# Moving the gate projection z and its Silu from the head of a pass to the end of the attention one pass earlier

## The chip, the cores and the metric

The kernel runs on one core of a Trainium2 chip. The metric is the device time of one launch in microseconds (us). Engines are called PE (TensorE), DVE (VectorE), ACT (ScalarE), POOL (GpSimd) and SP (SyncE, the DMA queue).

## The reference

Sixteen sequences of 512 tokens with 256 features pass through two layers. Each layer is an adaptive layer norm, a mixer, a second adaptive layer norm and a feed-forward. Layer 0 has causal attention with 16 heads and a ternary feed-forward of 1024 hidden units. Layer 1 has a selective scan and a linear layer quantised in blocks. What the change touches is in the selective scan:

```python
xz = x @ W_in                      # 256 -> 2 * 512
xp, z = jnp.split(xz, 2, axis=-1)
...                                # delta, B, C from xp; y = scan over 16 states
y = y + D[None, None, :] * xp
y = y * jax.nn.silu(z)             # the gate
return y @ W_out
```

## The kernel before

Activations lie with features on the partitions and 512 tokens along the free dimension, so a 512-wide vector is `IM` = 4 tiles of 128x512. The work is a software pipeline over sequences. Pass `b` runs for sequence `b` the attention of layer 0 (flag `att`) and its feed-forward (`ffn`), for sequence `b-1` the first half of layer 1 (`pre`: norm, projections, and the scan's states 0 to 11), and for sequence `b-2` the rest of layer 1 (`fin`: states 12 to 15, called "tail", the gate, the output projection and the quantised layer). 14 steady passes (b = 2 to 15, two loop turns of seven) have all flags. Pass 1 has no `fin`. Pass 16 has only `fin` and `pre`, and pass 17 only `fin`.

Each engine runs its own instruction list in order, written out by hand in `tensor_pass`, `scalar_pass`, `vector_pass` and `gpsimd_pass`. Semaphores join them, and `since(signal, n)` is the count that a signal has when its n-th event of this pass is over. So an instruction that waits holds up all that stands behind it on its engine.

A pass has three stretches that matter here:

- the head: attention scores and their softmax for the first head groups ("quads") on all engines, with the tail states of the scan between them. `gate_in(m)` (L1019) makes z tile m on PE from `h3`, the normed input that the pass before left in SBUF. `gate_silu(m)` (L1547) turns it into `z_s`. Since `pre_affine` (L250) overwrites `h3`, it waits until all four z tiles are made, and `in_proj` (L1031) waits for `pre_affine`.
- the end of attention: last row sums (L1168), `turn_sums(3)` (L1175), `att_proj` (L1184), residual, then the norm of the feed-forward: `ffn_mean` (L218), `ffn_centre` (DVE L230), square (ACT L239), `ffn_var` (L224), `ffn_rstd` (ACT L243, L245), `ffn_scale` (DVE L234), `ffn_affine` (ACT L1430), `split_h` (POOL L686). Between these stand `fin_cols` (ACT L1635), `fin_ff` (PE L1091) and the first steps of the scan's state 2: `spread` (PE L897, the state's B or C row on all partitions, in PSUM banks 0 and 1), `copy_b` (ACT L1412), `times_b` (DVE L1920), `decay` (ACT L1388, into banks 2 and 3), `scan` (DVE L1931), `times_c` (DVE L1940).
- the feed-forward: `up(0)` to `up(7)` and `mid(0)` to `mid(17)` on PE (all L942), beside the states 2 to 11 of the scan on DVE and POOL. `up(n)` from n = 2 waits for `gate_up(n-2)` (DVE L1955), and `gate_up(n)` waits for `up_gate(n)` (ACT L1438, the Silu of the feed-forward).

The order on DVE around the change is `ffn_scale, times_b(2,0), ff_add(0), scan(2,0), times_b(2,1), ff_add(1), times_c(2,0), gate_up(0), scan(2,1), gate_up(1)`. [...] The head works with the natural-log and exponential table, so the Silus of z need a load ahead of them (`L1547 ACT_TABLE_LOAD`) and one back after them (`L1549`). The feed-forward loads the Silu table again (`L1438 ACT_TABLE_LOAD`).

Of the kernel before, what the change touches and what calls it, by code (L numbers as in the profile page):

```python
# [12 lines left out]
ACT = mybir.ActivationFunctionType  # L13
AX = mybir.AxisListType

P = 128
D = 256
DC = D // P
T = 512
# [28 lines left out]
def build(nc, a, y_fm, x2_store=None):  # L48
    B = a["x_fm"].shape[0] - 1
    ctx = ExitStack()  # L50
    with ctx:
# [3 lines left out]
        def sem(name):  # L55
            s = ctx.enter_context(nc.semaphore(name))
            sems.append(s)
            return s
# [63 lines left out]
        def part(at, *dims):  # L122
            n = int(np.prod(dims))
            v = room[:, at - REST:at - REST + n] if at >= REST else kept[:, at:at + n]
            if len(dims) == 1:
                return v
            names = "abcd"[:len(dims)]
            kw = {names[i]: dims[i] for i in range(1, len(dims))}
            return v.rearrange(f"p ({' '.join(names)}) -> p {' '.join(names)}", **kw)
# [11 lines left out]
        row_max = part(REST + 11264, 2, TT, P)  # L141
        o_sb = part(REST + 12288, QUADS, T)
        qk_sq = part(REST + 18432, 2, T)
        qk_rs = [part(REST + at, 2, T)[:, i, :] for at in (16384, 14336) for i in range(2)]
        next_log = part(REST + 16384, T)
        o_rep = part(REST + 14336, TT, P)
        o_rec = part(REST + 14336 + TT * P, TT * 4)

# [16 lines left out]
        def bank(i):  # L165
            return ps[:, i, :]
# [36 lines left out]
        b_by_pool, b_copied = sem("b_by_pool"), sem("b_copied")  # L203
        tail_copied, tail_by_pool, head_copied, head_by_pool = (
            sem(n) for n in ("tail_copied", "tail_by_pool", "head_copied", "head_by_pool"))
        z_done, z_ready, gated, out_done, out_added = (sem(n) for n in ("z_done", "z_ready", "gated", "out_done", "out_added"))
        tok_done, tok_copied, quantised, back_done, back_copied, ff_done, ff_added, out_ready, rotated = (
            sem(n) for n in ("tok_done", "tok_copied", "quantised", "back_done", "back_copied", "ff_done", "ff_added", "out_ready", "rotated"))

# [282 lines left out]
        def each(flag, n, *signals):  # L492
            for x in signals:
                per_pass[x.num] = (flag, n)
# [31 lines left out]
        each("fin", TAIL, tail_copied)  # L526
        each("fin", 2 * TAIL, tail_u, tail_by_pool)
        each("fin", IM * TAIL, tail_a, tail_scanned, tail_y, tail_acc)
        each("fin", IM, z_done, z_ready, gated)
        each("fin", DC, out_done, out_added, tok_done, tok_copied, back_done, back_copied, ff_done, ff_added, out_ready)  # L530
        each("fin", 2 * QN, quantised)
        each("fin", 16, stored)
# [80 lines left out]
        def gpsimd_pass(pool, p):  # L613
# [104 lines left out]

            def gate_out(h):
                if fin:  # L720
                    pool.wait_ge(z_ready, since(z_ready, IM))
                    pool.wait_ge(tail_acc, since(tail_acc, IM * (TAIL - 1) + 2 * h + 2))
                    pool.tensor_tensor(pair_of(acc, h), pair_of(acc, h), pair_of(z_s, h), ALU.mult).then_inc(gated, 2)

# [113 lines left out]
        def tensor_pass(pe, p):  # L838
# [61 lines left out]
            def ffn_mean():  # L900
                if ffn:
                    pe.wait_ge(att_added, since(att_added, DC))
                    pe_mean(pe, xa, k_ffn, 4)

            def ffn_var():
                if ffn:
                    pe_var(pe, k_ffn, 4)
# [102 lines left out]
                    mm.then_inc(v_done, 1)  # L1010

            def gate_in(m):
                if fin:
                    if m >= 2:
                        pe.wait_ge(z_ready, since(z_ready, m - 1))
                    elif pre:
                        pe.wait_ge((ln_cent, ln_norm)[m], k_pre.number)
                    for c in range(DC):
                        mm = pe.matmul(bank((FB, FA)[m % 2]), win[:, c, DI + m * P:DI + (m + 1) * P], h3[:, c, :], start=(c == 0),  # L1019
                                       stop=(c == DC - 1))  # L1020
                    mm.then_inc(z_done, 1)

            def in_proj(m):
                if pre:
                    pe.wait_ge(ln_out, k_pre.outs + DC)
                    if m >= 2:
                        pe.wait_ge(xp_copied, since(xp_copied, m - 1))
                    elif fin:
                        pe.wait_ge(z_ready, since(z_ready, 3 + m))
                    for c in range(DC):  # L1030
                        mm = pe.matmul(bank((FB, FA)[m % 2]), win[:, c, m * P:(m + 1) * P], h3[:, c, :], start=(c == 0), stop=(c == DC - 1))  # L1031
                    mm.then_inc(xp_done, 1)
# [54 lines left out]
            def fin_ff(m):  # L1087
                if fin:
                    pe.wait_ge(back_copied, since(back_copied, 2))
                    for c in range(DC):  # L1090
                        mm = pe.matmul(bank((FA, FB)[m]), wdq[:, c, m * P:(m + 1) * P], xd_t[:, c, :], start=(c == 0), stop=(c == DC - 1))  # L1091
                    mm.then_inc(ff_done, 1)
# [78 lines left out]
            def turn_sums(quad):  # L1171
                if att:
                    pe.wait_ge(o_spread, since(o_spread, quad + 1))
                    for i in range(TT):
                        mm = pe.transpose(bank(4)[:, i * P:(i + 1) * P], o_rep[:, i, :], ident[:, :])  # L1175
                    mm.then_inc(o_turned, 1)

            def att_proj(quad):
                if att:
                    if quad == 0:  # L1180
                        pe.wait_ge(exp_done, since(exp_done, 3 * QUADS))
                    pe.wait_ge(o_normed, since(o_normed, quad + 1))
                    for m in range(DC):
                        mm = pe.matmul(bank(m), wu[:, quad, m * P:(m + 1) * P], o_sb[:, quad, :], start=(quad == 0), stop=(quad == QUADS - 1))  # L1184
                        if quad == QUADS - 1:
                            mm.then_inc(att_out, 1)
# [19 lines left out]
            scores(1, 0)  # L1206
            pre_var()
            scores_turned(0, 0)
            gate_in(0)
            tail_spread(1, 1)  # L1210
            scores(1, 1)
            gate_in(1)
            gate_in(2)
            tail_spread(0, 2)
            gate_in(3)
            scores_turned(0, 1)
            tail_spread(1, 2)
            in_proj(0)
# [58 lines left out]
            values(3, 2)  # L1277
            row_sums(3)
            att_proj(1)
            turn_sums(3)  # L1280
            att_proj(2)
            att_proj(3)
            fin_back(0)
            fin_back(1)
            ffn_mean()
            spread(0, 2)
            ffn_var()
            fin_ff(0)
            spread(1, 2)
            fin_ff(1)  # L1290
            up(0)
            up(1)
            up(2)
# [44 lines left out]
        def scalar_pass(act, p):  # L1338
# [39 lines left out]
            def decay(n, h):  # L1378
                if pre:
                    for m in (2 * h, 2 * h + 1):  # L1380
                        s = at_of(n, m)
                        if s >= 2:
                            act.wait_ge(scanned, since(scanned, s - 1))
                        else:
                            act.wait_ge(dt_ready, since(dt_ready, 1))
                            if att:
                                act.wait_ge(exp_done, since(exp_done, 3 * QUADS))
                        act.activation(bank(2 + m % 2), dt[:, m, :], ACT.Identity, bias=1.0,  # L1388
                                       scale=a_neg[:, m, n:n + 1]).then_inc(a_ready, 1)

# [102 lines left out]

            def pre_affine():
                if pre:
                    if fin:
                        act.wait_ge(z_done, since(z_done, IM))
                    act.wait_ge(mod_ready, since(mod_ready, 2 * att + pre + 2 * fin))
                    act_affine(act, h3, k_pre, m1, CA, SA)

# [32 lines left out]
            def copy_v(half):  # L1533
                if att:
# [2 lines left out]
                    act.activation(v_pad[:, 2 * half:2 * half + 2, :, 0:HS], bank(4).rearrange("p (t h d) -> p t h d", t=2, d=HS),  # L1537
                                   ACT.Copy).then_inc(v_copied, 1)

            def gate_silu(m):  # L1540
                if fin:
                    act.wait_ge(z_done, since(z_done, m + 1))
                    act.wait_ge(quantised, since(quantised, 0))
                    if att:
                        act.wait_ge(ver_even, since(ver_even, 2))
                        act.wait_ge(ver_odd, since(ver_odd, 2))
                    act.activation(z_s[:, m, :], bank((FB, FA)[m % 2]), ACT.Silu).then_inc(z_ready, 1)  # L1547
                    if m == IM - 1:
                        act.preload_act_table_set(LN_EXP)  # L1549

            def copy_xp(m):
# [122 lines left out]
            pre_rstd()  # L1674
            exp_probs(0, 0)
            split(7, 8, 9)
            gate_silu(0)
            tail_decay(2, 0, 1, 2, 3)
            gate_silu(1)
            gate_silu(2)  # L1680
            copy_tail(2)
            pre_affine()
            gate_silu(3)
            exp_probs(0, 1)
            split(10)
            copy_xp(0)
# [47 lines left out]
            fin_rows(1)  # L1734
            exp_probs(3, 2)
            copy_out(3)
            decay(2, 0)
            ffn_square()
            fin_cols()
            copy_b(2)  # L1740
            ffn_rstd()
            ffn_affine()
            up_gate(0)
            decay(2, 1)
            fin_bias(0)
# [66 lines left out]
        def vector_pass(dve, p):  # L1812
# [346 lines left out]
            ffn_scale()  # L2159
            times_b(2, 0)  # L2160
            ff_add(0)
            scan(2, 0)
            times_b(2, 1)
            ff_add(1)
            times_c(2, 0)
            gate_up(0)
            scan(2, 1)
# [206 lines left out]
```

## Time and profile before

| | |
|---|---|
| median of 3 runs | 4182.8 us (4182.35 to 4186.44) |
| the profiled execution | 4179.75 us, span 4178.0 us, mean granted TensorE clock 0.933 |
| busy over the span | PE 85%, DVE 80%, POOL 66%, ACT 60% |
| a steady pass | 234 to 236 us, of which some 93 us feed-forward |

In the profile a row of the timeline merges neighbouring instructions of one line: it gives the start, the busy time, the engine, line, operation and shapes, the count, and in brackets how long the engine sat idle before it and what ended that. An f32 matmul of 128x512 is recorded as two instructions. [...]

### The profile page before, as it was taken

To read this page: it belongs to the slowest core of one execution; us is meant where nothing else is said; L and a number is where in the kernel's file an instruction comes from. 1 tells how busy PE (TensorE), PEld (TensorE's weight loads), DVE (VectorE), ACT (ScalarE), POOL (GpSimd) and SP (SyncE) were. 2 spreads that over 40 slices of the span, in tenths; PEclk is the share of its full clock that TensorE was granted. 3 is DMA by queue.
4 is the path that set the end of the run, shared out by engine and by line. 5 is a ranking of instruction groups with operands and counts; after the bars stand their busy time and mean duration, and the time that the engine had idled before them with its cause. 6 is when DMAs were issued, how large, how long until landed. Compare 5 with 4: busy or idle time off the path is not lost. (4 is left out here: it accounts for less than half of the span.)

```text
span 4178.0 us, 51797 instructions
## 1 busy us (share of the span) xinstructions
PE 3549.6 (85%) x17261; PEld 2100.9 (50%) x17261; DVE 3332.0 (80%) x3710; ACT 2515.8 (60%) x3575; POOL 2757.6 (66%) x2024
## 2 busy tenths in 40 slices
PE   5698888989999898989898898989999898989513
PEld 3363645646474655646473554647464554636201
DVE  4514788979898888979897897979888897979694
ACT  3345566767567576757666676657667676756431
POOL 0132766768686776768685776769586776769563
PEclk9698999999999999999999999999999999999756
DMA  4630201203030211203020211203030211203000
GB/s 170 249 104 16 86 31 51 71 16 107 1 107 16 82 41 51 71 16 107 6 102 17 72 50 40 82 6 117 1 106 16 71 51 35 87 6 102 0 5 5
DMA packets 69441, 247.83 MB, mean 59 GB/s; under 512 B 9600, under 2 KB 10112, under 8 KB 68736
## 3 DMA queue, kind: packets, MB, share of 16 engines
q1 hardware_dynamic: 66816, 235.28, 16.7%
q10 hardware_dynamic: 2304, 8.39, 0.5%
q8 instruction: 187, 3.06, 0.3%
q14 instruction: 134, 1.10, 0.1%
HBM read 212.19 MB, written 31.46 MB: 58 GB/s over the span
## 5 line engine op out<-in xcount | busy, mean ns | idle before, releaser
L680 POOL TENSOR_TENSOR kept<-kept,hb 128x512 f32<-128x512 f32 x640 | 811.4, 1301 | 67.9 <-DVE hb L1940 67.7
L1931 DVE TENSOR_TENSOR_SCAN hb<-ps,hb 128x512 f32<-128x512 f32 x640 | 745.0, 1205 | 17.5 <-ACT ps L1388 12.5
L942 PE MATMUL ps<-hid_bhi,wring 128*128 128x512 f32 x1536 | 629.3, 410 | 72.2 <-issue 55.7
L942 PE MATMUL ps<-hid_blo,wring 128*128 128x512 f32 x1536 | 621.5, 405 | 0.0
L1388 ACT ACTIVATE ps<-kept,a_neg 128x512 f32<-128x512 f32 x640 | 423.1, 691 | 174.4 <-DVE hb L1931 174.4
L942 PE MATMUL ps<-hid_ahi,wring 128*128 128x512 f32 x1280 | 517.1, 404 | 8.0 <-POOL hid_alo L695 8.0
L648 POOL TENSOR_TENSOR kept<-kept,hb 128x1024 f32<-128x1024 f32 x128 | 300.4, 2364 | 323.2 <-DVE hb L1875 297.9
L942 PE MATMUL ps<-hid_alo,wring 128*128 128x512 f32 x1280 | 504.8, 394 | 0.0
L2003 DVE TENSOR_REDUCE room<-ps 128x4 f32<-128x2048 f32 (+3 forms) x256 | 375.1, 1486 | 111.4 <-PE ps L1118 99.1
L633 POOL TENSOR_SCALAR_AFFINE_SELECT room<-room 128x512 f32<-128x512 f32 x256 | 221.3, 877 | 353.0 <-ACT room L1595 352.8
L1940 DVE TENSOR_TENSOR hb<-hb,ps 128x512 f32<-128x512 f32 x640 | 404.0, 673 | 0.2
L1595 ACT ACTIVATE room<-ps 128x2048 f32<-128x2048 f32 (+1 forms) x192 | 305.1, 1589 | 157.3 <-PE ps L1144 157.2
L942 PEld LDWEIGHTS ps<-hid_bhi,wring 128*128 128x128 f32 x1536 | 299.3, 195 | 174.8 <-issue 75.7
L942 PEld LDWEIGHTS ps<-hid_blo,wring 128*128 128x128 f32 x1536 | 298.9, 195 | 68.3
L1868 DVE TENSOR_TENSOR_SCAN hb<-hb 128x1024 f32<-128x1024 f32 x128 | 315.2, 2473 | 10.3 <-POOL hb L705 4.1
L1920 DVE TENSOR_TENSOR hb<-kept,ps 128x512 f32<-128x512 f32 x480 | 305.1, 676 | 9.3 <-POOL kept L657 6.5
L942 PEld LDWEIGHTS ps<-hid_ahi,wring 128*128 128x128 f32 x1280 | 240.5, 188 | 85.1 <-POOL hid_alo L695 19.7
L1116 PE MATMUL ps<-room 32*128 32x512 f32 (+3 forms) x2048 | 218.7, 497 | 66.3 <-ACT room L1595 46.5
L942 PEld LDWEIGHTS ps<-hid_alo,wring 128*128 128x128 f32 x1280 | 240.6, 188 | 58.3 <-issue 4.1
L1144 PE MATMUL ps<-room 32*128 32x512 f32 (+3 forms) x2048 | 210.3, 505 | 42.3 <-DVE room L2003 26.2
L657 POOL TENSOR_TENSOR kept<-kept,hb 128x1024 f32<-128x1024 f32 x64 | 151.0, 2359 | 137.2 <-DVE hb L1902 135.9
L695 POOL TENSOR_TENSOR hid_alo<-ln_s,hid_ahi 128x512 fp32r<-128x512 f32 x128 | 167.4, 1308 | 82.8 <-ACT hid_ahi L1443 73.0
(200 smaller groups left out, 7449.8 us busy)
## 6 DMA issues: line engine op xcount, KB each, us to landing
wring<-w_hi SPq DMA_DIRECT2D x352, 512.0 KB, 3.3
kept<-in_wffn SPq DMA_DIRECT2D x22, 512.0 KB, 6.2
w_hi<-wring SPq DMA_DIRECT2D x22, 512.0 KB, 6.9
w_lo<-wrest SPq DMA_DIRECT2D x22, 512.0 KB, 5.1
xn<-in_x_fm SPq DMA_DIRECT2D x17, 512.0 KB, 3.5
out_fm<-xc ACTq DMA_DIRECT2D x16, 512.0 KB, 5.3
room<-in_wmod SPq DMA_DIRECT2D x2, 1536.0 KB, 8.1
win<-in_win SPq DMA_DIRECT2D x1, 1024.0 KB, 8.4
```

What stands on the lines that cost most here:

```text
L633: pool.affine_select(blk, blk, [[0, 4], [1, P]], ALU.is_ge, 0.0, base=0, channel_multiplier=-1).then_inc(p_masked, 1)
L648: pool.tensor_tensor(pair_of(acc, h), pair_of(acc, h), pair_of(hb, h), ALU.add).then_inc(tail_acc, 2)
L680: pool.tensor_tensor(acc[:, m, :], acc[:, m, :], hb[:, s % 8, :], ALU.add).then_inc(acc_done, 1)
L942: mm = pe.matmul(bank(bk), wring[:, r % 3, at + k * P:at + (k + 1) * P], src[i][:, k, :], start=(k == 0 and i == 0), stop=(k == K - 1 and ...
L1116: pe.matmul(bank(g)[:, at:at + w], q_ver[r, p, c, i * P:(i + 1) * P], k_ver[r, p, c, 0:w], start=True, stop=False)
L1388: act.activation(bank(2 + m % 2), dt[:, m, :], ACT.Identity, bias=1.0, scale=a_neg[:, m, n:n + 1]).then_inc(a_ready, 1)
L1595: act.activation(probs[u], ps[:, 0:4, 0:G_WIDTH[u]], ACT.Exp).then_inc(exp_done, 1)
L1868: dve.tensor_tensor_scan(both, pair_of(hb, 2 + h).rearrange("p a t -> p (a t)"), both, 0.0, ALU.mult, ALU.add).then_inc(tail_scanned, 2)
L1920: dve.tensor_tensor(hb[:, s % 8, :], u[:, m, :], bank(0), ALU.mult).then_inc(b_ready, 1)
L1931: dve.tensor_tensor_scan(hb[:, s % 8, :], bank(2 + m % 2), hb[:, s % 8, :], 0.0, ALU.mult, ALU.add).then_inc(scanned, 1)
L1940: dve.tensor_tensor(hb[:, s % 8, :], hb[:, s % 8, :], bank(1), ALU.mult).then_inc(y_ready, 1)
L2003: ins = dve.tensor_reduce(cols, ps[:, 0:4, at:at + (i + 1) * P], AX.X, ALU.max, negate=True)
```

## The change

- `gate_in(m)` moves in PE's list to the end of attention and runs under the flag `pre`: z is now made in the pass that also makes `xp`, one pass before the gate is applied. `gate_in(0)` stands ahead of `turn_sums(3)`, `gate_in(1)` behind `ffn_mean`, `gate_in(2)` behind `fin_ff(0)`, `gate_in(3)` behind `fin_ff(1)`. The tiles go to PSUM banks 2 and 3, which the attention has just left.
- ACT copies tiles 0 and 1 as they are (`copy_z`) into `z_s`, makes the Silu of tiles 2 and 3 from PSUM once the Silu table is loaded (`gate_silu`), and then the Silu of tiles 0 and 1 in place (`gate_silu_copied`, 128x1024).
- Since banks 2 and 3 hold z, `decay(2,0)` moves from ahead of `ffn_square` to behind the two Silus, and on DVE `scan(2,0)` moves behind `times_b(2,1)` and `ff_add(1)`. On PE, `spread(0,2)` now stands behind `ffn_var`, no longer ahead of it.
- `z_s` holds z through the feed-forward and the next head, so three scratch buffers that lay on it move (`qk_rs`, `next_log`).
- Two waits go: `pre_affine` no longer waits for this pass's z tiles, `in_proj` no longer for its Silus. The table loads around the Silus in the head go.

```diff
-        qk_rs = [part(REST + at, 2, T)[:, i, :] for at in (16384, 14336) for i in range(2)]
-        next_log = part(REST + 16384, T)
+        qk_rs = [xp[:, 2, :], xp[:, 3, :]] + [part(REST + 14336, 2, T)[:, i, :] for i in range(2)]
+        next_log = qk_sq[:, 0, :]
...
             def gate_out(h):
-                    pool.wait_ge(z_ready, since(z_ready, IM))
+                    pool.wait_ge(z_ready, since(z_ready, 0))
...
             def gate_in(m):
-                if fin:
+                if pre:
                     if m >= 2:
-                        pe.wait_ge(z_ready, since(z_ready, m - 1))
-                    elif pre:
-                        pe.wait_ge((ln_cent, ln_norm)[m], k_pre.number)
+                        pe.wait_ge(z_copied, since(z_copied, m - 1))
+                    else:
+                        pe.wait_ge(scanned, since(scanned, 0))
+                        if att:
+                            pe.wait_ge(exp_done, since(exp_done, 3 * QUADS))
...
             scores_turned(0, 0)
-            gate_in(0)
             tail_spread(1, 1)
             scores(1, 1)
-            gate_in(1)
-            gate_in(2)
             tail_spread(0, 2)
-            gate_in(3)
...
             att_proj(1)
+            gate_in(0)
             turn_sums(3)
...
             ffn_mean()
+            gate_in(1)
+            ffn_var()
             spread(0, 2)
-            ffn_var()
             fin_ff(0)
+            gate_in(2)
             spread(1, 2)
             fin_ff(1)
+            gate_in(3)
             up(0)
...
                         else:
                             act.wait_ge(dt_ready, since(dt_ready, 1))
-                            if att:
-                                act.wait_ge(exp_done, since(exp_done, 3 * QUADS))
+                            act.wait_ge(z_ready, since(z_ready, m + 1))
...
+            def copy_z(m):
+                if pre:
+                    act.wait_ge(z_done, since(z_done, m + 1))
+                    if fin:
+                        act.wait_ge(quantised, since(quantised, 2 * QN - 1))
+                    act.activation(z_s[:, m, :], bank(2 + m), ACT.Copy).then_inc(z_copied, 1)
...
+            def gate_silu_copied():
+                if pre:
+                    act.wait_ge(z_copied, since(z_copied, 2))
+                    act.activation(pair_of(z_s, 0), pair_of(z_s, 0), ACT.Silu).then_inc(z_ready, 2)
+                    if not ffn:
+                        act.preload_act_table_set(LN_EXP)
...
             copy_out(3)
-            decay(2, 0)
+            copy_z(0)
             ffn_square()
             fin_cols()
+            copy_z(1)
             copy_b(2)
             ffn_rstd()
             ffn_affine()
+            gate_silu(2)
+            gate_silu(3)
+            decay(2, 0)
+            gate_silu_copied()
             up_gate(0)
...
             ff_add(0)
-            scan(2, 0)
             times_b(2, 1)
             ff_add(1)
+            scan(2, 0)
             times_c(2, 0)
```

## Rows read from the trace of the kernel before

**Rows 1.** Busy time of PE, PEld, DVE, ACT, POOL, then PEclk: head, feed-forward.
```profile
2236.20:2252.40 16.20, 16.13 (x76) 6.86 (x75) 15.53 (x11) 14.24 (x18) 8.65 (x5) 1.00 0.01 2
...
2350.50:2438.50 88.00, 86.78 (x363) 67.30 (x363) 85.77 (x110) 62.67 (x102) 82.94 (x66) 1.00 0.36 121
```

**Rows 2.** Timeline of PE and ACT in that head, and L1547 over the run.
```profile
2241.32 3.65 PE L1019 MATMUL ps<-kept,win 128*128 128x512 f32 x8
...
2248.39 0.49 PE L868 MATMUL ps<-bc_parts,bc_sel 128*128 128x512 f32 x1
2248.82 3.70 PE L1031 MATMUL ps<-kept,win 128*128 128x512 f32 x8
...
2250.56 1.88 ACT L1595 ACTIVATE room<-ps 128x2048 f32<-128x2048 f32 x1
...
L1547 ACT ACTIVATE room<-ps x64: 570/582/601, 588.9 to 4093.4; 128x512 f32<-128x512 f32 x64
```

**Rows 3.** Timeline of DVE in the same head.
```profile
2242.62 2.32 DVE L1875 TENSOR_TENSOR hb<-hb,ps 128x1024 f32<-128x1024 f32 x2
...
2247.13 1.21 DVE L1859 TENSOR_TENSOR hb<-kept,ps 128x1024 f32<-128x1024 f32 x1
...
2253.58 1.23 DVE L2003 TENSOR_REDUCE room<-ps 128x4 f32<-128x1024 f32 x1 [1.45 <-PE ps L1118]
```

**Rows 4.** Timeline of PE, end of attention of that pass.
```profile
2323.12 1.96 PE L1184 MATMUL ps<-room,wu 128*128 128x512 f32 x4
2326.31 0.66 PE L1175 MATMUL ps<-ident,room 128*128 128x128 f32 x4 [1.23 <-POOL room L640]
...
2335.63 3.64 PE L224 MATMUL ps<-ln_s,mean_mat 128*128 128x512 f32 x4 [2.17 <-ACT ln_s L239]
...
2346.40 0.77 PE L942 MATMUL ps<-hid_bhi,wring 128*128 128x512 f32 x1 [3.47 <-issue]
...
2349.63 0.39 PE L942 MATMUL ps<-hid_bhi,wring 128*128 128x512 f32 x1
```

**Rows 5.** Timeline of DVE, ffn_centre and the first gate_up, same pass.
```profile
2333.26 1.22 DVE L230 TENSOR_TENSOR ln_x<-xa,ps 128x1024 f32<-128x1024 f32 x1 [2.08 <-PE ps L218]
...
2350.56 0.75 DVE L1955 SCALAR_TENSOR_TENSOR ln_s<-ps,s,ln_x 128x512 f32<-128x512 f32 x1 [2.15 <-ACT ln_x L1438]
```

**Rows 6.** Timeline of the same stretch one pass later: DVE, PE and ACT.
```profile
2570.04 1.22 DVE L230 TENSOR_TENSOR ln_x<-xa,ps 128x1024 f32<-128x1024 f32 x1 [2.08 <-PE ps L218]
...
2579.34 2.33 DVE L1931 TENSOR_TENSOR_SCAN hb<-ps,hb 128x512 f32<-128x512 f32 x2
...
2582.82 1.27 DVE L1940 TENSOR_TENSOR hb<-hb,ps 128x512 f32<-128x512 f32 x2
2585.85 0.75 DVE L1955 SCALAR_TENSOR_TENSOR ln_s<-ps,s,ln_x 128x512 f32<-128x512 f32 x1 [1.76 <-ACT ln_x L1438]
...
2572.40 1.98 PE L224 MATMUL ps<-ln_s,mean_mat 128*128 128x512 f32 x4 [2.17 <-ACT ln_s L239]
...
2573.21 0.60 ACT L1412 ACTIVATE b_rows<-ps 128x512 f32<-128x512 f32 x1
...
2580.03 1.28 ACT L1438 ACT_TABLE_LOAD   x1
2585.71 1.29 ACT L1388 ACTIVATE ps<-kept,a_neg 128x512 f32<-128x512 f32 x2
```

**Rows 7.** PE busy and PEclk: ffn_var's stretch (7.50 us), up(0)'s (3.60 us).
```profile
681.90:689.40 7.50, 5.65 (x13) 1.00 0.03 12
692.80:696.40 3.60, 3.55 (x10) 0.63 0.00 0
...
2335.40:2342.90 7.50, 7.27 (x13) 0.77 0.01 2
...
3748.00:3755.50 7.50, 5.65 (x13) 1.00 0.05 21
```

**Rows 8.** Timeline of PE: the first instruction of the next pass.
```profile
2441.31 1.13 PE L989 MATMUL ps<-ln_x,wqk 128*128 128x512 f32 x2 [1.54 <-ACT ln_x L1352]
```

More of the change, by code:

```diff
@@ L205, in build @@
             sem(n) for n in ("tail_copied", "tail_by_pool", "head_copied", "head_by_pool"))
-        z_done, z_ready, gated, out_done, out_added = (sem(n) for n in ("z_done", "z_ready", "gated", "out_done", "out_added"))
+        z_done, z_copied, z_ready, gated, out_done, out_added = (
+            sem(n) for n in ("z_done", "z_copied", "z_ready", "gated", "out_done", "out_added"))
         tok_done, tok_copied, quantised, back_done, back_copied, ff_done, ff_added, out_ready, rotated = (
@@ L528, in build @@
         each("fin", IM * TAIL, tail_a, tail_scanned, tail_y, tail_acc)
-        each("fin", IM, z_done, z_ready, gated)
+        each("fin", IM, gated)
+        each("pre", IM, z_done, z_ready)
+        each("pre", 2, z_copied)
         each("fin", DC, out_done, out_added, tok_done, tok_copied, back_done, back_copied, ff_done, ff_added, out_ready)
@@ L1012, in gate_in @@
             def gate_in(m):
-                if fin:
+                if pre:
                     if m >= 2:
-                        pe.wait_ge(z_ready, since(z_ready, m - 1))
-                    elif pre:
-                        pe.wait_ge((ln_cent, ln_norm)[m], k_pre.number)
+                        pe.wait_ge(z_copied, since(z_copied, m - 1))
[3 more added lines that the diff above has]
+                            pe.wait_ge(exp_done, since(exp_done, 3 * QUADS))
                     for c in range(DC):
-                        mm = pe.matmul(bank((FB, FA)[m % 2]), win[:, c, DI + m * P:DI + (m + 1) * P], h3[:, c, :], start=(c == 0),
+                        mm = pe.matmul(bank(2 + m % 2), win[:, c, DI + m * P:DI + (m + 1) * P], h3[:, c, :], start=(c == 0),
                                        stop=(c == DC - 1))
@@ L1027, in in_proj @@
                         pe.wait_ge(xp_copied, since(xp_copied, m - 1))
-                    elif fin:
-                        pe.wait_ge(z_ready, since(z_ready, 3 + m))
                     for c in range(DC):
@@ L1495, in pre_affine @@
                 if pre:
-                    if fin:
-                        act.wait_ge(z_done, since(z_done, IM))
+                    act.wait_ge(z_done, since(z_done, 0))
                     act.wait_ge(mod_ready, since(mod_ready, 2 * att + pre + 2 * fin))
@@ L1538, in copy_v @@
                                    ACT.Copy).then_inc(v_copied, 1)
+            def copy_z(m):
[4 more added lines that the diff above has]
+                    act.activation(z_s[:, m, :], bank(2 + m), ACT.Copy).then_inc(z_copied, 1)
             def gate_silu(m):
-                if fin:
+                if pre:
                     act.wait_ge(z_done, since(z_done, m + 1))
[L1543 to L1548, printed above, removed]
+                    if fin:
+                        act.wait_ge(quantised, since(quantised, 2 * QN))
+                    act.activation(z_s[:, m, :], bank(2 + m % 2), ACT.Silu).then_inc(z_ready, 1)
+            def gate_silu_copied():
+                if pre:
+                    act.wait_ge(z_copied, since(z_copied, 2))
+                    act.activation(pair_of(z_s, 0), pair_of(z_s, 0), ACT.Silu).then_inc(z_ready, 2)
+                    if not ffn:
                         act.preload_act_table_set(LN_EXP)
@@ L1676, in scalar_pass @@
             split(7, 8, 9)
-            gate_silu(0)
             tail_decay(2, 0, 1, 2, 3)
-            gate_silu(1)
-            gate_silu(2)
             copy_tail(2)
             pre_affine()
-            gate_silu(3)
             exp_probs(0, 1)
```

## Prediction

> **What bounds the kernel now.** I read the busy time by stretch first. In the feed-forward PE is busy 86.78 and DVE 85.77 of 88.0 us, and in the piece of the head where z is made PE shows 16.13 and DVE 15.53 of 16.20 us [rows 1]. So both stretches look full on PE and on DVE at once. The reader should see that a busy share can't tell which of the two sets the time there. The timelines can: where DVE follows itself without a gap and PE only fills the time between DVE's results, work taken off PE buys nothing. 14 passes are alike, so one pass is followed instruction by instruction and multiplied. The end of attention comes in two kinds: in some passes ffn_var runs at half clock, in others at full clock [rows 4, 6, 7].
>
> **The head: what is removed.** PE loses four tiles of two matmuls, each recorded as two. Eight records take 3.65 us from the first start to the last end, so one tile of four holds PE for about 4 x 0.43 = 1.7 us, and four tiles for 6.9 us [rows 2]. ACT loses two table loads of 1.28 us [rows 6] and four Silus of 0.58 us [rows 2], 4.9 us.
>
> Where does that time go? After scores(1,1) PE begins two z tiles at 2241.32 [rows 2]; without z its next instruction is tail_spread(0,2). It waits for DVE L1875, which ends at 2244.94. The next one, scores_turned(0,1), waits for find_max(1,1), which stands on DVE between L1875 and the L1859 at 2247.13. Then comes tail_spread(1,2), which waits for that L1859 to end at 2248.34 and starts at 2248.39 [rows 2, 3]. None of these three moves. in_proj(0) and (1) stand behind it on PE and fill 2248.82 to 2252.5, and scores(1,2) stand behind them; DVE waits 1.45 us for these scores [rows 3]. ACT's exp_probs(0,1) would indeed start some 2.1 us earlier than 2250.56, since scores_turned(0,1) are over by 2248.4 [rows 2], but PE is still in in_proj then. The gain of the head is 0 to 0.1 us. I take 0. An upper bound is the 1.45 us of DVE's wait: beyond that DVE is the bound itself.
>
> **The head: what may be lost.** PE now idles from 2241.3 to 2244.94, does one 0.5 us spread, and idles again to 2247.2. [...] Ahead of up(0), 3.47 us of idle time is followed by a mean granted clock of 0.63 or less in all 14 [rows 4, 7]. [...] What it costs depends on how much of the slow stretch lies in the idle time itself. Bounds: 0, and 3.64 - 1.98 = 1.7 us, if all of it lies on scores_turned(0,1), the spread and in_proj. Each lost us comes out one for one at scores(1,2), for which DVE already waits. I take 1.0 us, a little over the middle, as the gap is longer than the 2.17 us one.
>
> [...]
>
> **The end of attention: what is added.**
> 1. gate_in(0), 1.7 us, stands ahead of turn_sums(3), where PE idles 1.23 us by the record and could issue from 2323.12 + 1.7 = 2324.85 [rows 4]. It ends at 2326.55, turn_sums(3) started at 2326.31: +0.25 us on the path weigh(3), att_add, ffn_mean.
> 2. gate_in(1), 1.7 us, fits into the 2.17 us ahead of ffn_var [rows 4]: 0. It fills that gap, so ffn_var should run at 1.98 us in all passes. gate_in(2) and (3) fit into the 3.47 us ahead of up(0) [rows 4]: 3.4 us, 0.
> 3. spread(0,2) now stands behind ffn_var and copy_b(2) is still ahead of ffn_rstd on ACT. So ffn_rstd waits for a spread (0.5 us) and a copy of 0.60 us after ffn_var [rows 2, 6]: +1.1 us.
> 4. The Silus and decay(2,0) wait for the table load. In the pass of rows 6, count from the start of ffn_centre (L230, 2570.04). The table load began at 9.99 and now begins at 9.99 + 1.1 = 11.1, ends at 12.4. Two Silus of 0.58 us: 13.6. First half of decay(2,0), 1.29/2: 14.2. DVE has done times_b(2,1) and ff_add(1) before that, and waits. scan(2,0) 2.33 us: 16.6. times_c(2,0) 1.27 us: 17.85. Then gate_up(0) can start. Before it started at 15.81 in this pass and at 17.30 in the one with the slow ffn_var [rows 5, 6]. So +2.04 in one kind and +0.55 in the other, +1.3 on the mean of seven and seven. up_gate(0) is ready at 11.1 + 1.28 + 1.16 + 1.29 + 1.06 (a 1024-wide Silu, taken as two of 0.58 less a start) = 15.9, ahead of DVE. The copies copy_z(0) and (1), 0.6 us each, lie in ACT's free time around ffn_square: 0.
> 5. up(0) will run at full clock: its eight matmuls took 2346.40 to 2349.63 = 3.2 us at half clock [rows 4] and take some 1.9 at 0.24 us each (363 in 86.78 us) [rows 1]. That gives PE 1.35 us, but up(2) waits for gate_up(0) and up(3) for gate_up(1), which come 1.3 us later. The gain is spent waiting: 0.
>
> Is the delay given back later? From gate_up(0) on, DVE's list has no slack but 2.2 us in 88 [rows 1]. PE stands 1.54 us at the next pass's start, until the norm that DVE and ACT finish last is there [rows 8]. So DVE carries the delay to the end of the pass: no.
>
> No DMA is moved, SP's waits are on up and mid counts only, and POOL's gate_out waits for less than before.
>
> **Sum.** A steady pass: 1.0 (head) + 0.25 + 1.3 = +2.55 us. 14 of them: +36 us. Passes 1 and 16 also take on the end-of-attention work, and pass 17 loses z work in a stretch bound by the scan: estimate +2. The profiled execution's 4179.75 becomes 4218. The median of the runs stands 3 us above the profiled execution, so I forecast 4221 us.
>
> **Rivals.**
> - A, as above: 4221; with 0.5 to 1.7 us for the clock of the head 4214 to 4231, which is its own range.
> - B, the head's clock stays up: 14 x 1.55 + 2 = +24, 4207. For it: seven times in 14 a gap of 2.17 us did no harm. Against: the new gap is longer.
> - C, the head gives its bound and the rest goes as forecast: scores(1,2) come 1.45 us sooner because in_proj or exp_probs held them. 14 x (1.55 - 1.45) + 2 = +3: 4186, no change. Against: in_proj itself can't start sooner.
> - D, faster: PE and not DVE sets the time from up(0) on. Then the clock won in the last stretch counts: ffn_var 1.66 us in half the passes, 0.83, and up(0) 1.35 us, against 0.25 + 1.1. Per pass -0.83, 14 of them -12: 4171. It decides if up(2) doesn't wait for gate_up(0). For it: PE is busy 86.78 of 88 us [rows 1]. Against: the scan of 2.33 us now starts after the Silus.
> - E, worse: the head has a second slow stretch behind the first, of which half costs (1.7 + 0.9 = 2.6 us), and step 4 costs 2.04 in every pass, since the slow ffn_var of seven passes is only swapped for slowness elsewhere: 14 x (2.6 + 0.25 + 2.04) + 2 = +70, 4253.
>
> [...]
>
> **How the numbers follow.** Chances: A 0.46, B 0.16, C 0.13, D 0.17, E 0.08. A change within 0.2%, 8.4 us, can't be told from none: that is C, 0.13. Faster by more is D, 0.17. Slower by more is A, B and E, 0.70. The range reaches from D nearly to E, 4170 to 4250, and leaves out about half of either.
>
> **What would show it.** In the trace after: in the head PE idles over 3 us behind scores(1,1), PEclk falls below 1 in many heads, in_proj takes over 3.7 us there, and DVE's wait for L1118 at find_max(1,2) grows from 1.45 us. At the end of attention ffn_var takes 1.98 us in all passes, PEclk at up(0) is 1.00, the wait of ACT's L243 ends on the spread and its copy, and from ffn_centre to gate_up(0) there are about 17.9 us. up(2) waits for DVE. It would be wrong if DVE had another wait ahead of gate_up(0) that now vanishes, if in_proj starts earlier than 2248.82 of this pass, or if the middle of the attention, which runs at half clock for a few us somewhere in each pass, shifts by more than a us on the mean.

## The result and the profile after

The kernel after takes 4203.26 us (median of 5 runs, 4203.02 to 4206.53), the kernel before 4182.8 us: ratio 1.0053, 95% interval 1.0042 to 1.0064. It is slower by 20.5 us; forecast were 4221 us, +38. Its profiled execution took 4203.05 us. One execution of the kernel of experiment 4 (6465 us) and two of the kernel before in the same session (4689 and 6771 us) were disturbed and are left out of all that follows.

The head lines of the page of the kernel after: busy time of PE, DVE and ACT, and PEclk, the TensorE clock that was granted as a share of full speed, in 40 slices:

```profile
span 4201.3 us, 51741 instructions
...
PE 3542.9 (84%) x17261; PEld 2106.9 (50%) x17261; DVE 3329.8 (79%) x3710; ACT 2492.5 (59%) x3561; POOL 2756.2 (66%) x2024
...
PEclk8698999999999999999998999999999999999655
```

The mean clock is 0.927, before it was 0.933. The shares show next to nothing, so I cut every steady pass at four instructions of DVE: `pre_centre` (starts the pass), `fin_centre`, `ffn_centre` and the first `gate_up`. Means over the 14 steady passes in us, worked out from their start times:

| | head: pre_centre to fin_centre | middle: fin_centre to ffn_centre | ffn_centre to gate_up(0) | gate_up(0) to next pre_centre | pass |
|---|---|---|---|---|---|
| before | 61.65 | 41.11 | 16.52 | 115.83 | 235.11 |
| after | 63.47 | 39.75 | 17.14 | 116.32 | 236.68 |
| difference | +1.82 | -1.36 | +0.62 | +0.49 | +1.57 |

14 x 1.57 = 22.0 us; the two profiled spans differ by 23.3, so 1.3 us lie in the passes ahead of the steady ones and behind them.

**Head.** The timeline of PE, DVE and ACT in one head after. Its pass starts at 2486.6, that of [rows 2, 3] at 2231.8:

```profile
2494.25 0.93 PE L1119 MATMUL ps<-room 32*128 32x384 f32 x8 [1.70 <-ACT room L1606]
...
2499.78 0.79 PE L871 MATMUL ps<-bc_parts,bc_sel 128*128 128x512 f32 x1 [3.00 <-DVE hb L1887]
...
2502.04 2.09 PE L1147 MATMUL ps<-room 32*128 32x384 f32 x16 [1.47 <-DVE room L2015]
2504.65 4.09 PE L1034 MATMUL ps<-kept,win 128*128 128x512 f32 x8
...
2505.67 1.22 DVE L1887 TENSOR_TENSOR hb<-hb,ps 128x1024 f32<-128x1024 f32 x1
...
2509.75 1.23 DVE L2015 TENSOR_REDUCE room<-ps 128x4 f32<-128x1024 f32 x1 [2.86 <-PE ps L1121]
```

PE now idles 3.00 us ahead of tail_spread(0,2) and 1.47 us ahead of scores_turned(0,1). in_proj takes 4.09 us for eight records instead of 3.70, and DVE's wait for scores(1,2) has grown from 1.45 [rows 3] to 2.86 us. Its own slices of 4 us of that head (span, PE busy and count, PEclk, DMA share, GB/s), and then of the same 11 us of another head:

```profile
2486.60:2490.60 4.00, 3.01 (x17) 1.00 0.01 4
2490.60:2494.60 4.00, 2.30 (x15) 1.00 0.00 0
2494.60:2498.60 4.00, 2.18 (x24) 0.60 0.00 0
2498.60:2502.60 4.00, 1.35 (x5) 0.50 0.00 0
2502.60:2506.60 4.00, 4.00 (x21) 0.62 0.00 0
...
2730.30:2741.30 11.00, 6.71 (x44) 0.53 0.01 2
```

The same 11 us of two heads before:

```profile
2239.80:2250.80 11.00, 10.93 (x59) 1.00 0.01 2
...
2473.84:2484.84 11.00, 10.93 (x59) 1.00 0.00 0
```

PE runs at half clock (granted 0.50 over 2498.60 to 2502.60) for most of those 11 us, and some slow stretch stands there in all 14 passes. In eleven of them the fall comes 8.1 to 9.3 us behind the start of the pass. It begins ahead of the gap of 3.00 us, which opens at 2496.78: a mean of 0.60 over 2494.60 to 2498.60 can't come from the last 1.8 of those 4 us. What lies ahead of it is the idle 1.70 us, PE's wait for the exponentials. In the other three the same 1.70 us is not followed by a fall. The clock falls 13.4 to 13.7 us behind the start, when the long gap, 3.51 us there, is over. The pass that starts at 819.47 is one of these; PE busy, count and PEclk ahead of that gap and behind it:

```profile
827.47:831.07 3.60, 1.67 (x24) 1.00 0.00 0
832.67:836.27 3.60, 1.84 (x9) 0.56 0.00 0
```

**End of attention.** Timeline of PE, ACT and DVE one attention later in the same pass:

```profile
2580.54 1.88 PE L1024 MATMUL ps<-kept,win 128*128 128x512 f32 x4
...
2591.52 1.98 PE L225 MATMUL ps<-ln_s,mean_mat 128*128 128x512 f32 x4 [0.69 <-ACT ln_s L240]
2592.94 0.79 PE L900 MATMUL ps<-bc_parts,bc_sel 128*128 128x512 f32 x1
...
2607.09 0.51 PE L945 MATMUL ps<-hid_bhi,wring 128*128 128x512 f32 x1 [1.77 <-DVE ln_s L1967]
...
2593.77 0.60 ACT L1414 ACTIVATE b_rows<-ps 128x512 f32<-128x512 f32 x1 [0.84 <-PE ps L900]
2594.27 0.68 ACT L244 ACTIVATE ln_s<-ps,eps 128x512 f32<-128x512 f32 x1
...
2599.87 1.28 ACT L1553 ACT_TABLE_LOAD   x1
2601.16 1.09 ACT L1553 ACTIVATE room<-ps 128x512 f32<-128x512 f32 x2
2602.14 1.31 ACT L1390 ACTIVATE ps<-kept,a_neg 128x512 f32<-128x512 f32 x2
...
2589.16 1.22 DVE L231 TENSOR_TENSOR ln_x<-xa,ps 128x1024 f32<-128x1024 f32 x1 [2.08 <-PE ps L219]
...
2602.86 2.34 DVE L1943 TENSOR_TENSOR_SCAN hb<-ps,hb 128x512 f32<-128x512 f32 x2 [2.92 <-ACT ps L1390]
...
2606.30 0.74 DVE L1967 SCALAR_TENSOR_TENSOR ln_s<-ps,s,ln_x 128x512 f32<-128x512 f32 x1
```

Now ffn_var takes 1.98 us. ACT's copy_b waits 0.84 us for the spread, and the variance's logarithm stands behind the copy. The scan waits 2.92 us for decay(2,0), itself behind the table load and two Silus. gate_up(0) starts 17.14 us behind ffn_centre, in all 14 passes within 0.01; before it was 15.22 to 17.60. up(2) waits 1.77 us for gate_up(0).

The stretches from ffn_var, at up(0), and behind gate_up(0), again with PEclk in the fourth column:

```profile
2591.40:2598.90 7.50, 7.38 (x18) 1.00 0.00 0
2601.30:2604.90 3.60, 3.54 (x15) 1.00 0.00 0
2608.70:2612.70 4.00, 4.00 (x13) 0.66 0.00 0
```

The slow clock of [rows 7] is gone from both places in all 14 passes, but there is a new slow stretch behind gate_up(0). In twelve of the passes (without those at the end of a loop turn) the time from gate_up(0) on is 115.26 or 115.27 us in three, where this stretch is missing, and 116.0 to 116.2 us in nine, where it is there. Before, it was 116.3 us in two of those twelve, where the slow stretch of up(0) lasted beyond gate_up(0), and 115.26 to 115.79 in ten. The two passes at the ends of loop turns went from 127.01 and 108.23 to 129.12 and 109.00 us, which makes 2.9 of the 14 x 0.49 = 6.9 us of that stretch.

### The profile page after: what moved, and what is told of

Its sections match the earlier page's. It is cut to its first block and busy times, and to the rows that moved or that the text cites. A ratio compares the mean times of both kernels' runs of the same rounds, so it can differ in the third digit from the quotient of the medians.

```text
span 4201.3 us, 51741 instructions
## 1 busy us (share of the span) xinstructions
PE 3542.9 (84%) x17261; PEld 2106.9 (50%) x17261; DVE 3329.8 (79%) x3710; ACT 2492.5 (59%) x3561; POOL 2756.2 (66%) x2024
## 5 line engine op out<-in xcount | busy, mean ns | idle before, releaser
L1119 PE MATMUL ps<-room 32*128 32x512 f32 (+3 forms) x2048 | 223.4, 507 | 90.6 <-ACT room L1606 70.8
L1147 PE MATMUL ps<-room 32*128 32x512 f32 (+3 forms) x2048 | 214.1, 515 | 65.0 <-DVE room L2015 46.9
L672 POOL TENSOR_TENSOR hb<-kept,b_rows 128x512 f32<-128x512 f32 x160 | 208.0, 1307 | 27.6 <-ACT b_rows L1414 25.2
```

The lines of the kernel that those rows point to most:

```text
L1119: pe.matmul(bank(g)[:, at:at + w], q_ver[r, p, c, i * P:(i + 1) * P], k_ver[r, p, c, 0:w], start=True, stop=False)
```

## The experiments

Ratios are to the kernel before, on the same chip and in the same session, with 95% intervals. Its median was 4184.1 us in the session of experiments 1 to 4, 4183.6 in that of 5 to 8 and 4186.0 in that of 9 and 10. The first question was the head, the largest term.

**1. Kernel after, with the idle PE time of the head filled.** Four tiles of the same size and places as the old z tiles, whose results nobody reads. Theory K, the clock, has the head back at 61.6 us, DVE's wait for find_max(1,2) at 1.45 us and the time at about 4178, or at some 4197 with the slow stretches in the middle again.

```diff
             scores_turned(0, 0)
+            head_fill(0)
             tail_spread(1, 1)
             scores(1, 1)
+            head_fill(1)
+            head_fill(2)
             tail_spread(0, 2)
+            head_fill(3)
             scores_turned(0, 1)
```

> The changed kernel, with four tiles of idle work put on TensorE where z stood in the head (same weights, operand xb, result read by nobody). [...] Rival S: the loss comes from the moved scratch buffers and waits; then the head stays at 63.5 us and the time at 4203.

Measured: 4183.93 us, 0.9998 (0.9989 to 1.0008). A head takes 61.39 us, the others 40.41, 17.13 and 115.99. Its head over the same 11 us, in_proj, and DVE's find_max(1,2):

```profile
2485.10:2496.10 11.00, 10.93 (x59) 1.00 0.00 0
...
2493.98 3.59 PE L1041 MATMUL ps<-kept,win 128*128 128x512 f32 x8
...
2498.58 1.23 DVE L2026 TENSOR_REDUCE room<-ps 128x4 f32<-128x1024 f32 x1 [1.21 <-PE ps L1128]
```

Work that computes nothing brings 19 us back. In the 14 steady passes it is 24.7 us; some 5 of them are lost ahead of these (pass 2 starts at 587.2 us, after at 582.7, though the edit changes nothing there; why isn't shown). So the head's cost is the clock: 63.47 - 61.39 = 2.08 us a pass. And with the clock up, the removed waits, table loads (two of the five of 1.28 us in a pass before) and Silus are worth 61.65 - 61.39 = 0.26 us a pass, as against 0 to 0.1 forecast. It shows at find_max(1,2), where DVE waits 1.21 us instead of 1.45 [rows 3]: in_proj starts 16.91 us behind the start of the pass instead of 17.01 and takes 3.59 us instead of 3.70.

**2. Kernel before, with z left out and nothing moved.** The gate multiplies by the accumulator itself, so PE, ACT and the waits lose all that belongs to z.

```diff
             scores_turned(0, 0)
-            gate_in(0)
             tail_spread(1, 1)
             scores(1, 1)
-            gate_in(1)
-            gate_in(2)
             tail_spread(0, 2)
-            gate_in(3)
```

> The kernel before, with z left out altogether (no gate projection, no Silu, no table loads around them; the gate multiplies by acc instead). Theory K: leaving the work out of the head gains nothing and costs the clock: head 63.5 us, end of attention as before (16.5 us), the middle between 39.7 and 41.1 us; the time is 4183 to 4208, no faster than before. Rival P, z's work counts by itself: 6.9 us of TensorE and 4.9 us of ScalarE less a pass give at least the 1.45 us that DVE waits, 4163 or less.

Measured: 4193.84 us, 1.0023 (1.0013 to 1.0033). A kernel that does less is slower by 9.7 us (4184.1 before, in the same session). Head 63.22 (+1.57), middle 40.02 (-1.09), 16.73 (+0.21), 115.84: 0.68 x 14 = 9.5 us. The stretch of the head and that of the middle from 2 us behind fin_centre:

```profile
2486.60:2497.60 11.00, 5.99 (x44) 0.74 0.01 1
2543.50:2555.50 12.00, 9.51 (x72) 0.86 0.01 1
```

The head pays with no work added anywhere. The middle gets shorter here too, so an emptied head is enough for that, with the end of attention as it was. Experiment 6 shows that it isn't the only way.

**3. Kernel after, with the spread of state 2 ahead of ffn_var again.**

```diff
             gate_in(1)
-            ffn_var()
             spread(0, 2)
+            ffn_var()
             fin_ff(0)
```

> The changed kernel, with spread(0,2) back ahead of ffn_var. By my step 3, ffn_rstd then starts right behind ffn_var: 0.7 us less from ffn_centre to gate_up(0) (17.1 to 16.4 us), 14 passes 10 us, 4193. Rival: ScalarE's chain of Silus is late for another reason, or the feed-forward gives it back: 4203.

Measured: 4196.51 us, 1.0031 (1.0021 to 1.0041), 6.7 us less than the kernel after. ffn_centre to gate_up(0) is 16.42, so this order alone cost 0.72 us a pass. From gate_up(0) on it is 115.71. PE waits as long for gate_up(0) as after, yet is at full clock behind it in 13 of 14 passes:

```profile
2597.02 0.50 PE L945 MATMUL ps<-hid_bhi,wring 128*128 128x512 f32 x1 [1.76 <-DVE ln_s L1967]
...
2598.60:2602.60 4.00, 3.47 (x16) 1.00 0.01 2
```

So the idle 1.77 us is not by itself what brings the slow stretch there.

**4. Kernel before, with idle matmuls ahead of ffn_var and of up(0).** It is meant to remove both slow stretches of the end of attention and nothing else: rival D by itself. Its stages are shown under experiment 10, where it ran again.

```diff
             spread(0, 2)
+            if ffn:
+                fill(1, xa, 2)
             ffn_var()
...
             fin_ff(1)
+            if ffn:
+                if pre:
+                    pe.wait_ge(head_y, since(head_y, IM * HEAD))
+                fill(5, xa, 3)
             up(0)
```

> The kernel before, with idle matmuls in two gaps: two f32 128x512 ahead of ffn_var, three ahead of up(0), results read by nobody. Theory K: ffn_var takes 1.98 us in all passes (0.8 us less on the mean) and up(0) 1.9 instead of 3.2 us, which lets gate_up(0) start 1.35 us earlier, since here DVE waits for it: 2.1 us a pass, 30 us, 4153. Rival D2: the slow stretches only move elsewhere, or DVE's later work sets the pass: 4175 to 4183.

Measured: 4145.54 us (median of five), 0.9904 (0.9889 to 0.9919). Faster by 0.96%, without any useful work saved, and some 8 us below the 4153 of theory K.

**5. Kernel after, with 1 and 3 together and decay(2,0) split.**

```diff
             gate_silu(2)
+            decay(2, 0, 0)
             gate_silu(3)
-            decay(2, 0)
+            decay(2, 0, 1)
             gate_silu_copied()
```

> The changed kernel with three mends: idle work in the head as in the first experiment, spread(0,2) ahead of ffn_var, and the first half of decay(2,0) between the Silus of tiles 2 and 3. Theory K and my step 4: 0.7 us (spread) and 0.55 us (scan(2,0) starts one Silu earlier) less than the first experiment's 4184, from ffn_centre to gate_up(0) 15.9 us in place of 17.1: 4166. Rival: gate_up(0) then waits for up_gate(0) on ScalarE or the feed-forward gives it back, 4174 or more.

Measured: 4161.47 us, 0.9947 (0.9930 to 0.9963). With 61.39, 40.23, 16.32 and 115.65 us, z can be moved at a gain, provided that its old place in PE's list isn't left empty. The split of the decay gave 16.42 - 16.32 = 0.1 us of the 0.55 expected. Seven of the 14 passes have no slow stretch at all; this window is one of them from its start to its end:

```profile
2461.93:2694.43 232.50, 217.43 (x1089) 1.00 0.17 55
```

**6. Kernel before, filled ahead of up(0) alone.**

```diff
             fin_ff(1)
+            if ffn:
+                if pre:
+                    pe.wait_ge(head_y, since(head_y, IM * HEAD))
+                fill(5, xa, 3)
             up(0)
```

> The kernel before, with idle matmuls ahead of up(0) only, none ahead of ffn_var. [...] 14 passes: 18 us, 4166, against 4146 of both fillers. Rival: the filler ahead of ffn_var did it all (4183) or this one did (4146).

Measured: 4146.21 us, 0.9913 (0.9897 to 0.9930), the same as both fillers and not the 4166 forecast. From ffn_centre to gate_up(0) it takes 15.53 us. PE in one pass, its filler (L1025) and up(0), and PEclk of the 7.5 us from ffn_var and of up(0):

```profile
2555.20 3.34 PE L224 MATMUL ps<-ln_s,mean_mat 128*128 128x512 f32 x4 [2.17 <-ACT ln_s L239]
...
2562.38 2.74 PE L1025 MATMUL ps<-xa,mean_mat 128*128 128x512 f32 x6
2565.67 0.47 PE L942 MATMUL ps<-hid_bhi,wring 128*128 128x512 f32 x1 [0.56 <-issue]
...
2554.50:2562.00 7.50, 6.80 (x13) 0.77 0.00 0
2565.00:2568.60 3.60, 3.04 (x14) 1.00 0.02 5
```

Here ffn_var is slow in 12 of 14 passes, but the middle takes 39.73 us instead of 41.11, with z in its old place and the head at full clock (61.64 us). So a full head doesn't by itself bring the long slow stretch of the middle.

**7. Kernel after, with tiles 2 and 3 of z left out.** The gate uses tiles 0 and 1 twice; idle matmuls stand in PE's list for the tiles left out, and decay(2,0) and scan(2,0) stand where they stood before.

```diff
             fin_ff(0)
-            gate_in(2)
+            if ffn:
+                if pre:
+                    pe.wait_ge(head_y, since(head_y, IM * HEAD))
+                fill(5, xa, 2)
             spread(1, 2)
             fin_ff(1)
-            gate_in(3)
+            if ffn:
+                fill(5, xa, 2)
             up(0)
...
             copy_z(1)
+            decay(2, 0)
             copy_b(2)
...
-            gate_silu(2)
-            gate_silu(3)
-            decay(2, 0)
             gate_silu_copied()
...
             ff_add(0)
+            scan(2, 0)
             times_b(2, 1)
             ff_add(1)
-            scan(2, 0)
             times_c(2, 0)
```

> The changed kernel without tiles 2 and 3 of z (the gate uses tiles 0 and 1 twice; idle matmuls stand in their two places), so that decay(2,0) can stand ahead of copy_b(2) and scan(2,0) ahead of times_b(2,1), as before. My step 4 says that the late decay holds gate_up(0): from ffn_centre to gate_up(0) 15.0 us in place of 17.1, 14 passes 30 us, 4173, with the head still slow (63.5 us). Rival: gate_up(0) is held by up_gate(0) behind the Silus or the table load: 16.5 us or more, 4195.

Measured: 4170.93 us, 0.9977 (0.9967 to 0.9987). ffn_centre to gate_up(0) is 15.33 instead of 17.14. ACT (decay(2,0) and up_gate(0)) and DVE:

```profile
2573.57 1.31 ACT L1398 ACTIVATE ps<-kept,a_neg 128x512 f32<-128x512 f32 x2
...
2584.53 0.69 ACT L1448 ACTIVATE ln_x<-ps,s 128x512 f32<-128x512 f32 x1 [1.28 <-PE ps L945]
...
2585.25 0.75 DVE L1973 SCALAR_TENSOR_TENSOR ln_s<-ps,s,ln_x 128x512 f32<-128x512 f32 x1 [0.86 <-ACT ln_x L1448]
```

The decay is done ahead of ffn_rstd, and gate_up(0) waits for its own Silu, which waits 1.28 us for up(0). The edit also leaves out the Silus of tiles 2 and 3; after, they hold ACT for 0.98 us (2601.16 to 2602.14), and by these rows they would have fitted into the 1.28 us, but no run has them there. With that said, decay(2,0) behind the table load is worth 1.8 us a pass, the largest price found at the end of attention.

**8. Experiment 4 and one idle matmul at each of two places in the middle.**

```diff
             row_sums(1)
+            if fin and att:
+                fill(FA, xa, 1)
             scores(3, 2)
...
             scores_turned(2, 2)
+            if fin and att:
+                fill(FB, xa, 1)
             turn_max(3)
```

> The kernel before with both fillers of the fourth experiment (4146) and one idle f32 matmul each ahead of scores(3,2) and turn_max(3). Theory K: the slow stretch some 10 us behind fin_centre goes too; the stretch from fin_centre to ffn_centre, 41.1 us on the mean before, falls to 39 us or less; 4125 to 4140. Rival: the idle matmuls there stand in the way of the attention's chain, 0.85 us each, 4146 to 4170.

Measured: 4145.12 us, 0.9908 (0.9892 to 0.9925), no better than experiment 4. The 12 us from 2 us behind fin_centre are clean, and the slow stretch has moved some 14 us on, to turn_sums(2) and the first att_proj:

```profile
2514.90:2526.90 12.00, 11.13 (x84) 1.00 0.01 2
...
2535.00:2540.00 5.00, 4.26 (x12) 0.66 0.00 0
```

The middle takes 40.8 to 41.0 us in 12 of 14 passes. In the other two (39.28 us) there is no slow stretch anywhere in the pass.

**9. Kernel after, with one head tile only,** behind scores(1,1).

```diff
             scores(1, 1)
+            head_fill(1)
             tail_spread(0, 2)
```

> The changed kernel with one tile of idle work in the head in place of four, behind scores(1,1), 1.7 us in a gap of 3.3 us. Theory K says that the head's loss is the clock's alone, so it takes only enough work to keep the clock up, not z's 6.9 us: head 61.4 us, 4184 as with four tiles. Should one tile not be enough, the head stays slow in some passes only, 62 to 63 us, 4185 to 4200. Rival: four tiles helped by their order or by delaying something; then one of them gives about a quarter, 4198.

Measured: 4195.11 us, 1.0023 (1.0013 to 1.0033): head 62.73, middle 39.71. One tile of four brings 0.74 of the 2.08 us, more than a quarter and far from all. Slices of 4 us from the start of one pass:

```profile
2486.20:2490.20 4.00, 2.29 (x15) 1.00 0.00 0
2490.20:2494.20 4.00, 4.00 (x27) 0.58 0.00 0
2494.20:2498.20 4.00, 2.06 (x8) 0.93 0.00 0
2498.20:2502.20 4.00, 4.00 (x21) 0.64 0.00 0
```

The clock comes back behind the tile and falls a second time. In 2 of 14 passes it doesn't fall again, and there the head takes 61.34 and 61.64 us, as with all four tiles in the same two passes (61.35 and 61.66). From 8 us behind the start of one of them:

```profile
3197.17:3201.17 4.00, 4.00 (x27) 0.57 0.02 4
3201.17:3208.17 7.00, 5.01 (x26) 1.00 0.00 0
```

So the first slow stretch costs nothing, and three tiles of work less save nothing: what costs is a clock that is still slow at scores_turned(0,1) and in_proj, on which DVE's next scores hang.

**10. The kernel of experiment 4 again.**

> The fourth experiment's kernel again, for its profile: ffn_centre to gate_up(0) 14.3 us in all passes, as in the eighth. It was as fast as the kernel with the filler ahead of up(0) alone (4146), so theory K needs the filler ahead of ffn_var to be paid back elsewhere: a longer slow stretch behind fin_centre, fin_centre to ffn_centre 40.5 us or more against 39.7 us. Rival: the filler ahead of ffn_var does nothing for ffn_var; then 15.5 us and 39.7 us.

Measured: 4144.37 us, 0.9901 (0.9884 to 0.9917), stages 61.64, 40.84, 14.34 and 115.67. In a pass with a slow stretch in the middle, and its ffn_var:

```profile
2516.40:2528.40 12.00, 9.40 (x70) 0.83 0.01 2
...
2558.45 1.98 PE L224 MATMUL ps<-ln_s,mean_mat 128*128 128x512 f32 x4 [0.45 <-ACT ln_s L239]
```

ffn_var and up(0) are clean in all passes and gate_up(0) follows after 14.34 us, 2.18 less than before. Against experiment 6 the filler of ffn_var wins 15.53 - 14.34 = 1.19 us there, and the middle loses 40.84 - 39.73 = 1.11. That is why one filler does as well as two.

## Why the prediction was right, and where its sizes were off

The direction and the mechanism were right: work taken out of the head buys almost nothing, the empty PE loses its clock (0.53 over 11 us of the head, before 1.00), and DVE carries the delay to the end of the pass. By terms, in us a pass:

| step | forecast | measured | from |
|---|---|---|---|
| head, removed work | 0 | -0.26 | experiment 1 against before |
| head, clock | +1.0 | +2.08 | after against experiment 1 |
| step 1, gate_in(0) ahead of turn_sums(3) | +0.25 | +0.26 | middle without a slow stretch: 39.30 before, 39.56 after |
| middle, clock | none | -1.6 | -1.36 less 0.26 |
| steps 3 and 4, up to gate_up(0) | +1.3 | +0.62 | stage table |
| from gate_up(0) on | 0 | +0.49 | stage table |
| sum | +2.55 | +1.57 | |

**The head's clock** was undersized by half, and it lies beyond the upper bound of 1.7 us that I gave. The bound took the price from one slow ffn_var, 3.64 us against 1.98. That the new gap would bring the clock down was read off two others before: 2.17 us ahead of ffn_var, which then took 3.59 to 3.68 us in seven of the 14 passes and 1.98 in the other seven, and 3.47 us ahead of up(0), whose 3.6 us had a granted clock of 0.50 to 0.63 in all 14. That it would cost 1.0 us was my estimate; no run shows that term, and the runs showed 2.08. The slow stretch here lasts 6.8 to 13.7 us, not one instruction. Its price goes by where it ends. Against experiment 1 it is 1.5 to 1.9 us in the eight passes where the clock is back 18.7 to 19.5 us behind the start of the pass, 2.2 to 2.4 us in the three at 20.3 to 20.5, and 3.0 to 3.1 us in the three at 21.8 to 22.0. With the small gain of the removed work the stage shows +1.82. I also placed the fall of the clock at the 3.0 us gap. That holds in three passes. In eleven it comes ahead of that gap, and in experiment 9, which fills behind scores(1,1) and leaves the place of gate_in(0) empty, the first fall is still there, but costs nothing.

Over the 11 us from 8 us behind the start of the pass the granted clock is 0.50 to 0.56 in eleven passes and 0.75 to 0.76 in three. At the end of attention, with the gaps filled, it is 1.00 at ffn_var and up(0) in all 14. That this didn't make the kernel faster is a matter of gate_up(0), which hung on the late scan and no longer on up(0).

**The missing term is the middle.** I had left the half clock behind fin_centre as it was and named its shift only as what would make the forecast wrong. It shifted by 1.6 us: before, some slow stretch stands there in 12 of 14 passes (the prediction says in each), and the five passes with the long one need 42.6 us, 3.3 more than the two without any. After, it is there in 5 of 14 and short. This is the largest error of all, and of opposite sign to the head's, so the total looks better than its parts; that it came out near the forecast is in part luck. That emptying the head shortens the middle is shown by experiment 2 (-1.09, the end of attention as before) and by experiment 1 (head filled, middle back at 40.41, which is half of the way). But experiment 6 has the middle at 39.73 with a full head, so the head isn't all that sets it. Why an early slow stretch spares a later one isn't shown.

**Step 1** was right, at +0.26. Its sum has a slip: 2323.12 + 1.7 is 2324.82 and not 2324.85, which makes +0.21. **Step 2** was right: ffn_var runs at full clock in all 14 passes, and PE's clock at up(0) is 1.00.

**Step 3** was named rightly, and mis-sized: +1.1 forecast, 0.72 by experiment 3. By the rows after, ffn_var ends at 2591.52 + 1.98 = 2593.50, the spread at 2592.94 + 0.79 = 2593.73, and the logarithm starts 0.50 us after the copy: 0.23 + 0.04 + 0.50 = 0.77. I had added whole durations, and neighbours overlap. **Step 4** came out 0.71 us short of its 17.85, hence +0.62 and not +1.3: the table load began at 10.71 behind ffn_centre (11.1 forecast), the scan 2.99 us later (3.1) and gate_up(0) 3.44 us after that (3.65). What it says of the order is borne out by experiment 7: decay(2,0) at its old place brings 1.8 us (with two Silus left out beside it, as said there).

**Step 5** holds as to its statement: up(0) at full clock gives nothing, since up(2) waits 1.77 us for gate_up(0), and DVE hands the delay on. It missed the slow stretch behind gate_up(0) (a clock of 0.66 over 4 us, behind PE's wait of 1.77 us), which costs some 0.8 us in the passes that have it. Experiment 3 has the same idle time (1.76 us) and the slow stretch in only one of 14 passes, so the wait is at most one condition of it. One pass at the end of a loop turn (129.12 us against 127.01) adds 1.3 us more than this; its cause is open.

**The rivals.** B (4207) came nearest in number and is false in its reason: the head's clock did fall, everywhere. C is refuted: a head at full clock gains 0.26 us, not 1.45, with z's places on PE filled (experiment 1) and no more with three of the four empty (the two passes of experiment 9). D is refuted for this kernel, since up(2) waits for gate_up(0); but its mechanism holds for the kernel before, where two fillers win 0.96%, some 40 us: nothing has been put ahead of gate_up(0) there. E is right about the long stretch in the head and wrong for the end.

**Open:** what settles where and for how long the slow stretch falls in the middle. Experiments 6, 8 and 10 show that filling one gap more moves it and in most passes doesn't remove it. No experiment sought a filling that keeps PE at full clock through every pass, though seven passes of experiment 5 are so; they take 232.5 to 232.8 us each, the two at full clock in experiment 8 some 230.5, against 235.11 on the mean before.

## What to carry to other kernels

Work that seems to hide under a DVE-bound stretch may still keep PE at full clock, as z did here (over 11 us of the head the clock was 1.00 with it or with idle matmuls in its place, and 0.53 in the kernel after, at 2.08 us a pass): before taking it out or moving it, look at the gaps that it leaves, and put idle matmuls into them if nothing else fits. The versions that beat both kernels here do just that: the kernel before with six extra matmul records ahead of up(0) takes 4146.21 us (-0.9%), and with the move and a filled head 4161.47 us (-0.5%). What is put at a busy place is to be costed by what stands behind it in the order of the slower engine (here the decay behind a table load and two Silus, 1.8 us a pass), not by its own length.

## What the runs showed of the hardware

- Removing work cost time: the kernel without z at all (experiment 2) takes 9.7 us more than the one with it.
- Behind 1.70 us of idle time in the head after, the granted clock was 0.60 over the next 4 us in one pass and 1.00 over the next 3.6 in another; behind 1.76 us at gate_up(0) in experiment 3 it was 1.00. The length of the last gap alone doesn't tell which clock follows.
- A slow stretch taken away at one place came back at another: from ffn_var into the middle (experiment 10 against 6: 1.19 us won, 1.11 lost), and from some 9 us behind fin_centre to 14 us later (experiment 8: a clock of 0.66 over 5 us), without changing the total (0.9901 and 0.9908 of the kernel before).
- Not every slow stretch cost time: one head of experiment 9 had a clock of 0.57 over 4 us and took 61.34 us, as at full clock throughout (61.35); the second slow stretch, which reached the matmuls that DVE waits for, cost 1.4 to 1.7 us in the other twelve.
